# Two of five tiles of attention probabilities turned over memory blocks instead of on TensorE

## The edit

Tiles 3 and 4 of a step's probabilities (BY_DMA = 2) are no longer turned by TensorE. When all four heads are scaled, SyncE stores both tiles of all heads (512 KB) to HBM and loads them back in four parts with 32 x 32 blocks in place, in runs of 128 bytes. VectorE turns the blocks of one tile in one instruction into a buffer in SBUF, from which ScalarE makes the upper part, and VectorE (tile 3) or GpSimd (tile 4) the lower part. One of the two buffers of the key blocks moves to the constants. The orders of all engines are changed. The diff, cut (SyncE, TensorE, ScalarE, VectorE and GpSimd in this order; for each its functions, then the part of its body around the new work; the orders of the other parts and the pieces of weights are left out):

```diff
+BY_DMA = 2
+ON_PE = KT + 1 - BY_DMA
...
-        key_blocks = [lora_bt[:].rearrange("p c n -> p (c n)"), down[:, 0:L]]
+        key_blocks = [lora_bt[:].rearrange("p c n -> p (c n)"), const[:, C_KEY:C_KEY + L]]
...
+        probs_turned = key_order_at
+        prob_blocks = down[:, 0:BY_DMA * QW]
+        prob_rows = nc.dram_tensor("prob_rows", (P, REP * BY_DMA * P), F32, kind="Internal").ap()
...
+            def store_probs(s):
+
+                sp.wait_ge(p_scaled, s.count(REP, REP))
+                if (s - 1).real:
+                    sp.wait_ge(probs_loaded, (s - 1).count(64, 64))
+                sp.dma_start(prob_rows.rearrange("p (h n) -> p h n", h=REP),
+                             probs[:, s.slot, :, ON_PE * P:NK]).then_inc(probs_stored, 16)
+
+            def load_probs(s):
+
+                sp.wait_ge(probs_stored, s.count(16, 16))
+                if (s - 1).real:
+                    sp.wait_ge(p_blocks_turned, (s - 1).count(BY_DMA, BY_DMA))
+                else:
+                    sp.wait_ge(up_done, 2 * CH)
+                rows = prob_rows.rearrange("(a x) (g n) -> x g a n", x=BLOCK, n=P)
+                for j in range(P // BLOCK):
+                    part = slice(j * BLOCK, (j + 1) * BLOCK)
+                    sp.dma_start(prob_blocks[part, :].rearrange("x (g a c) -> x g a c", a=P // BLOCK, c=BLOCK),
+                                 rows[:, :, :, part]).then_inc(probs_loaded, 16)
...
                 fetched = i + 3
+                if i.real:
+                    store_probs(i)
+                    load_probs(i)
                 if i.at == -1:
                     wait_weights(sp, 0, IN_PIECES)
                     sp.dma_start(w_raw[:, 0:REP * HID], w_o[0]).then_inc(w_loaded, 16)
+                if i.real and i.batch == 1 and i.group + 1 < HK:
+                    wait_weights(sp, i.group, PIECES)
                 if fetched.real:
                     store_keys(fetched)
-                    load_keys(fetched)
                 if i.real and i.batch == 1 and i.group + 1 < HK:
-                    wait_weights(sp, i.group, PIECES)
                     sp.dma_start(w_raw[:], w_qkv[i.group + 1]).then_inc(w_loaded, 16)
                 if i.real and i.batch == NB - 2 and i.group + 1 < HK:
                     wait_weights(sp, i.group + 1, IN_PIECES)
                     sp.dma_start(w_raw[:, 0:REP * HID], w_o[i.group + 1]).then_inc(w_loaded, 16)
+                if fetched.real:
+                    load_keys(fetched)
...
+                if k < ON_PE:
+                    pe.wait_ge(p_lo, s.count(ON_PE, k + 1))
+                else:
+                    pe.wait_ge(p_lo_turned, s.count(BY_DMA, k + 1 - ON_PE))
...
                     kv_projection(ahead)
+                if i.real:
+                    turn_probs(i, 0)
+                    turn_probs(i, 1)
                 if i.at == -2:
                     lora_up(1)
-                if i.real:
-                    turn_probs(i, 0)
-                    turn_probs(i, 1)
                 if after.real:
                     scores(after, 0)
                     scores(after, 1)
+                if ahead.real:
+                    q_projection(ahead)
                 if i.real:
                     weigh_values(i, 0)
-                    turn_probs(i, 2)
-                if ahead.real:
-                    q_projection(ahead)
+                    weigh_values(i, 1)
                 if i.at == -2:
                     turn_residual()
                 if i.real:
-                    weigh_values(i, 1)
-                    turn_probs(i, 3)
+                    turn_probs(i, 2)
                 if after.real:
                     scores(after, 2)
+                    scores(after, 3)
                 if i.real:
                     weigh_values(i, 2)
-                if after.real:
-                    scores(after, 3)
-                if i.real:
-                    turn_probs(i, 4)
+                if ahead.real:
+                    turn_new_key(ahead)
                 if before.real:
                     out_projection(before)
                 if ahead.real:
-                    turn_new_key(ahead)
                     turn_queries(ahead)
                 if i.real:
                     weigh_values(i, 3)
                     weigh_values(i, 4)
...
-                act.wait_ge(p_turned, s.count(5, k + 1))
+                if k < ON_PE:
+                    act.wait_ge(p_turned, s.count(ON_PE, k + 1))
+                else:
+                    act.wait_ge(p_blocks_turned, s.count(BY_DMA, k + 1 - ON_PE))
                 act.wait_ge(pv_done, s.count(5, k - 1))
-                nc.scalar.activation(pt_hi[:, (s.at + k) % 2, :], turn_ps[:, k % 2, :], ACT.Copy).then_inc(p_hi, 1)
+                nc.scalar.activation(pt_hi[:, (s.at + k) % 2, :], turn_ps[:, k % 2, :] if k < ON_PE else probs_turned[:],
+                                     ACT.Copy).then_inc(p_hi, 1)
...
-                if i.real:
-                    split_probs(i, 2)
                 if in_used:
                     split_weights(i.group + 1, 2, i + 2)
-                if i.real:
+                    split_weights(i.group + 1, 3, i + 2)
+                if i.real:
+                    split_probs(i, 2)
                     split_probs(i, 3)
-                if ahead.real:
-                    use_q(ahead)
                 if i.at == -2:
                     keep_residual((4, 6))
+                if ahead.real:
+                    use_q(ahead)
                 if after.real:
                     exponentials(after, 2)
                 if i.real:
                     split_probs(i, 4)
+                if in_used:
+                    split_weights(i.group + 1, 4, i + 2)
+                    split_weights(i.group + 1, 5, i + 2)
                 if after.real:
                     exponentials(after, 3)
...
+            def lo_turned_probs(s, k):
+                dve.wait_ge(p_hi, s.count(5, k + 1))
+                slot = (s.at + k) % 2
+                nc.vector.tensor_tensor(pt_lo[:, slot, :], probs_turned[:], pt_hi[:, slot, :].bitcast(F32),
+                                        ALU.subtract).then_inc(p_lo_turned, 1)
+
+            def turn_prob_blocks(s, k):
+                if k == ON_PE:
+                    dve.wait_ge(probs_loaded, s.count(64, 64))
+                if s.at or k > ON_PE:
+                    dve.wait_ge(p_lo_turned, s.count(BY_DMA, k - ON_PE))
+                nc.vector.transpose(probs_turned[:].rearrange("p (h n) -> p h n", h=REP),
+                                    prob_blocks.rearrange("p (h t n) -> p t h n", h=REP, t=BY_DMA)[:, k - ON_PE]
+                                    ).then_inc(p_blocks_turned, 1)
...
-                    lo_probs(i, 3)
+                    turn_prob_blocks(i, 3)
+                    lo_probs(i, 2)
                 if after.real:
                     mask_scores(after, 2)
-                    mask_scores(after, 3)
-                if ahead.real:
-                    newton(ahead, slice(0, REP), q_guessed, q_newton, q_scale_ready)
                 if i.at == -2:
                     mask_keys(range(NB // 2, NB))
+                if i.real:
+                    lo_turned_probs(i, 3)
+                    turn_prob_blocks(i, 4)
                 if after.real:
                     invert_sum(after, 2)
-                if i.real:
-                    lo_probs(i, 4)
+                    mask_scores(after, 3)
+                if ahead.real:
+                    newton(ahead, slice(0, REP), q_guessed, q_newton, q_scale_ready)
                 if after.real:
                     invert_sum(after, 3)
...
+            def lo_probs(s, k):
+                pool.wait_ge(p_hi, s.count(5, k + 1))
+                slot = (s.at + k) % 2
+                nc.gpsimd.tensor_tensor(pt_lo[:, slot, :], probs_turned[:], pt_hi[:, slot, :].bitcast(F32),
+                                        ALU.subtract).then_inc(p_lo_turned, 1)
...
+                if i.real:
+                    lo_probs(i, 4)
                 if after.real:
                     scale_probs(after, 2)
                     scale_probs(after, 3)
                 if ahead.real:
                     lo_keys(ahead)
```

More of the change, by code:

```diff
@@ L228, in program @@
         keys_stored, keys_loaded = sem("keys_stored"), [sem("keys_loaded0"), sem("keys_loaded1")]
+        probs_stored, probs_loaded, p_blocks_turned, p_lo_turned = (
+            sem("probs_stored"), sem("probs_loaded"), sem("p_blocks_turned"), sem("p_lo_turned"))
         blocks_turned, keys_hi, keys_lo = sem("blocks_turned"), sem("keys_hi"), sem("keys_lo")
@@ L298, in load_keys @@
                 elif s.at == 1:
-                    sp.wait_ge(up_done, 2 * CH)
+                    sp.wait_ge(keys_ordered, 1)
                 else:
@@ L388, in turn_queries @@
                 if (s - 2).real:
-                    pe.wait_ge(p_lo, (s - 2).count(5, 4))
+                    pe.wait_ge(p_lo, (s - 2).count(ON_PE, 2))
                 else:
```

(116 more changed lines are left out.)

## The computation

```python
x = x + lora(x, A, B, ids)                                 # 8 batches x 128 tokens x 512
q = rope(rmsnorm(x @ Wq.T, q_w), pos)                      # 32 heads of 128
k, v = rope(rmsnorm(x @ Wk.T, k_w), pos), x @ Wv.T         # 8 heads of 128
k_all = concatenate([k_cache[block_table], k])             # 512 + 128 keys
v_all = concatenate([v_cache[block_table], v])
scores = einsum('bqhd,bkhd->bhqk', q, repeat(k_all, 4)) / sqrt(128)
probs = softmax(where(valid, scores, -1e30))
o = einsum('bhqk,bkhd->bqhd', probs, repeat(v_all, 4))
out = x + o @ Wo
```

## Where the time went without the edit

| quantity | before |
|---|---|
| time, median of 3 runs | 1143.51 us |
| time of the profiled execution | 1141.41 us |
| its span | 1139.6 us |
| TensorE busy (weight loads beside it) | 97% (85%) |
| VectorE, ScalarE, GpSimd busy | 80%, 67%, 65% |
| granted TensorE clock, mean | 0.993 |
| DMA queue of SyncE; of GpSimd's gather, share of 16 engines | 20.7%; 9.7% |
| chain that ended last, TensorE's share | 93% |
| landing of a 64 KB key load after its issue | 2.5 us |
| VectorE's block transpose of 128 x 512 | 0.70 us |
| ScalarE's upper part of a tile of probabilities | 0.59 us |
| ScalarE's exponential of one head, with its sum | 0.92 + 0.19 us |
| ScalarE's squares and logarithm of the queries, start to end in one step | 1.8 us (513.35 to 515.12) |

### Profiler output for the unedited kernel

The page is one execution under the profiler, slowest core; times in us unless marked ns, Lnnn a source line. Parts: engine busy times, 40 slices in busy tenths (PEclk is TensorE's granted clock), DMA queues, the critical chain, the costliest instruction groups (busy, mean ns, idle before and its releaser), DMA issues.

```text
span 1139.6 us, 20496 instructions
## 1 busy us (share of the span) xinstructions
PE 1103.6 (97%) x6464; PEld 964.2 (85%) x6464; DVE 912.2 (80%) x2664; ACT 758.0 (67%) x2144; POOL 739.8 (65%) x845
## 2 busy tenths in 40 slices
PE   4789999999999999999999999999999999999997
PEld 2578888888888888888888888888888888888885
DVE  8778788877878878887888788787787878878784
ACT  3376676666767667666767667676676766676663
POOL 7675666665767567576676667666676756766651
PEclk9799999999999999999999999999999999999999
DMA  6224223233233323332232422424224322322220
GB/s 230 66 56 128 59 56 112 61 107 75 56 106 95 92 61 79 87 115 55 74 103 49 128 67 46 112 69 117 56 66 112 103 74 66 92 67 66 65 66 28
DMA packets 184588, 94.65 MB, mean 83 GB/s; under 512 B 138016, under 2 KB 171424, under 8 KB 182560
## 3 DMA queue, kind: packets, MB, share of 16 engines
q1 hardware_dynamic: 175264, 59.78, 20.7%
q0 software_dynamic: 9216, 33.56, 9.7%
HBM read 74.44 MB, written 18.87 MB: 82 GB/s over the span
## 4 chain that ended last, share of the span: by engine, by line
PE 93%; DVE 2%; ACT 1%; DMA 1%; issue 1%; POOL 0%; SPq 0%; POOLq 0%; DVEq 0%; ACTq 0%
PE score_ps L405 19%; PE proj_ps L339 13%; PE proj_ps L341 13%; PE proj_ps L340 13%; PE turn_ps L419 12%; PE o_ps L339 7%; PE o_ps L341 6%; PE o_ps L340 6%; PE turn_ps L394 2%; PE score_ps L385 1%; PE turn_ps L462 0%; DMA kv_raw<-kv,rows_now 0%; PE score_ps L451 0%; DVE pt_lo L726 0%; DMA key_rows<-kv_raw 0%
## 5 line engine op out<-in xcount | busy, mean ns | idle before, releaser
L983 POOL TENSOR_SCALAR probs<-probs,row_inv 128x640 f32<-128x640 f32 x256 | 208.1, 816 | 236.6 <-DVE row_inv L748 236.4
L564 ACT ACTIVATE probs<-probs,row_bias,inv_rms 128x640 f32<-128x640 f32 x256 | 235.3, 919 | 86.0 <-DVE row_bias L743 85.5
L559 ACT ACTIVATE pt_hi<-turn_ps 128x512 fp32r<-128x512 f32 x320 | 188.5, 590 | 155.1 <-PE turn_ps L419 155.1
L726 DVE TENSOR_TENSOR pt_lo<-turn_ps,pt_hi 128x512 fp32r<-128x512 f32 x320 | 216.6, 682 | 36.3 <-ACT pt_hi L559 31.9
L736 DVE CUSTOM_DVE_ANT_0 probs<-score_ps,mask 128x640 f32<-128x640 f32 x256 | 209.0, 816 | 9.0 <-PE score_ps L405 1.2
L339 PE MATMUL proj_ps<-wqkv_hi,xt_hi 128*128 128x256 f32 (+1 forms) x512 | 179.7, 351 | 7.1 <-DVE xt_lo L840 7.1
L419 PE MATMUL turn_ps<-const,probs 128*128 128x128 f32 x1280 | 181.5, 272 | 1.4 <-POOL probs L983 1.2
L341 PE MATMUL proj_ps<-wqkv_hi,xt_lo 128*128 128x256 f32 (+1 forms) x512 | 173.9, 340 | 0.0
L340 PE MATMUL proj_ps<-wqkv_lo,xt_hi 128*128 128x256 f32 (+1 forms) x512 | 172.3, 337 | 0.0
L419 PEld LDWEIGHTS turn_ps<-const,probs 128*128 128x128 f32 x1280 | 152.9, 140 | 20.4 <-POOL probs L983 1.4
L339 PE MATMUL o_ps<-pt_hi,v_hi 128*128 128x512 f32 x320 | 132.9, 415 | 6.4 <-DVE pt_lo L726 5.2
(11 more groups left out here) (108 smaller groups left out, 2342.2 us busy)
## 6 DMA issues: line engine op xcount, KB each, us to landing
key_rows<-kv_raw SPq DMA_DIRECT2D x64, 256.0 KB, 2.6
w_raw<-w_qkv SPq DMA_DIRECT2D x7, 1536.0 KB, 6.9
lora_bt<-key_rows SPq DMA_DIRECT2D x128, 64.0 KB, 2.5
down<-key_rows SPq DMA_DIRECT2D x128, 64.0 KB, 2.5
w_raw<-w_o SPq DMA_DIRECT2D x8, 1024.0 KB, 5.3
out<-acc SPq DMA_DIRECT2D x8, 256.0 KB, 2.2
probs<-x_t SPq DMA_DIRECT2D x2, 512.0 KB, 4.9
probs<-x_t SPq DMA_DIRECT2D x1, 1024.0 KB, 10.5
```

Source lines behind the costliest of these rows:

```text
L559: nc.scalar.activation(pt_hi[:, (s.at + k) % 2, :], turn_ps[:, k % 2, :], ACT.Copy).then_inc(p_hi, 1)
L564: nc.scalar.activation(row, row, ACT.Exp, bias=row_bias[:, s.slot, h:h + 1], scale=inv_rms[:, s.slot, h:h + 1], accum_out=row_sum[:, s.slo ...
L726: nc.vector.tensor_tensor(pt_lo[:, slot, :], turn_ps[:, k % 2, :], pt_hi[:, slot, :].bitcast(F32), ALU.subtract).then_inc(p_lo, 1)
L983: nc.gpsimd.tensor_scalar(row, row, row_inv[:, s.slot, h:h + 1], 1.0, ALU.mult, ALU.mult).then_inc(p_scaled, 1)
```

## Expected

The prediction took the ring through HBM, 17.3 us against 16.84 before, to set the step: about 0.46 us more in 64 steps, 29 us, plus 2 or 3 at the end, gave 1175 us, range 1098 to 1205.

## Measured

The edit cost 12.9% of the run time.

The changed kernel takes 1290.06 us (median of 4 runs, 1288.72 to 1291.85); the kernel before took 1142.72 us beside it. The ratio is 1.129, with a 95% interval of 1.127 to 1.131: 147 us slower, or 2.3 us in each of 64 steps.

What follows compares the result with a forecast made beforehand.

Steps and rivals of the forecast that it cites:

- this ring: From one step's store of probabilities through loads and next softmax to the next store: 17.3 us, setting the step.
- TensorE needs about 15.94 us for a step without eight of its transposes: TensorE's step of 16.84 us, less eight transposes worth about 0.9 us; if alone binding, 58 us back in 64 steps.
- the 0.9 us forecast for them: TensorE's weight loader: eight of 20 block transposes per step leave, taking 0.90 us with them.
- The 16.84 us: Step of the kernel before, in SyncE's queue: (544.87 - 426.97) / 7, the base for TensorE's new step.
- The store takes 3.2 us: Store of probabilities until its loads: twice the bytes of the key store, which took 2.66 us; estimated 3.2.
- The loads take 5.5 us and the gather adds 0.5: Four loads with twice the key loads' bytes: estimated 5.5 us, plus 0.5 where the gather shares the engines.
- The ring closes through ScalarE's split of tile 4, GpSimd's lower part and its two scalings: End of the ring, before the next store: split 0.6 us, lower part 1.3, two scalings 1.6.
- VectorE's new work fits in its idle time: VectorE per step: two added transposes, less one lower part of 0.68 us, fit in its idle time.
- the 1100 that the prediction named for TensorE as the limit: Other side: store and loads take 7.2 us, ring closes in 15.3, about 1100 us; faster by over 0.2%: 0.40.
- The sum: All terms around the ring, from store and loads to scalings and handovers: 17.3 us, more than 16.84 before.
- where 0.46 was forecast: Loss per step from the ring against the kernel before: about 0.46 us, 29 us in 64 steps.

## Review

### Why the prediction was wrong

The main cause of the outcome is that each step waits for a round trip of its own probabilities through HBM, and that the next step's round trip can't begin before the end of this one. With loads that fetched the rows stored a step earlier, and all work and all transfers kept, the kernel took 1151.9 us (one run) instead of 1290.1. (Nothing waits for these loads any more, so the 138 us hold what the gather of keys and values adds to them as well.)

The prediction had this ring. The step of it that failed is the size of the loads in it, the share of the gather above all: 6.0 us were forecast and 7.70 measured.

- TensorE needs about 15.94 us for a step without eight of its transposes: near. With the wait for the store gone and VectorE's small instructions moved, a step in which TensorE was busy throughout lasted 16.08 us. But the eight transposes were worth less than the 0.9 us forecast for them. The 16.84 us that it was taken off is a mean with steps in which weights are split; the kernel before adds an output projection every 16.72 us in most of its other steps, so 0.64 us came back. VectorE's additions of it in the kernel before:

```profile
501.77 0.69 DVE L752 TENSOR_TENSOR acc<-proj_ps,acc 128x512 f32<-128x512 f32 x1 [0.74 <-PE proj_ps L341]
...
518.49 0.69 DVE L752 TENSOR_TENSOR acc<-proj_ps,acc 128x512 f32<-128x512 f32 x1 [0.75 <-PE proj_ps L341]
```

- The turned blocks run in a ring, from the store of one step to the store of the next, that sets the step: right. Nearly half of the chain is the store, the issue and the landing of the loads, and in one step of the changed kernel, read from its trace from end to end, TensorE is not in it.
- The store takes 3.2 us: right, 3.24 in that step.
- The loads take 5.5 us and the gather adds 0.5: this is the step that failed. From the first issue to VectorE's transpose they took 7.66 us in the step that was read and 7.70 on average over 60 steps. In a step where no gather ran they took 5.90, so their own size was nearly met, and 7.69 in the step before it, with the gather. No row stood behind the 0.5 us; the gather adds 1.8 us by these two steps. With a gather of 128 bytes for each row instead of 4 KB the loads took 6.40 us on average, the step fell by as much as they did, and the kernel took 1214.4 us (one run).
- The ring closes through ScalarE's split of tile 4, GpSimd's lower part and its two scalings: not quite. VectorE's branch is 0.37 us longer, because two small instructions for the queries' scale last 0.84 and 0.65 us beside GpSimd's work instead of 0.17. Moved to where GpSimd is idle, they gave 21.7 us back (1268.4 us), and the ring closed as forecast. The part from VectorE's transpose to the next store came out at 7.98 us on average against 8.1 all the same, in part by luck: the squares and the logarithm took 1.60 us in the step that was read where 1.8 were forecast.
- VectorE's new work fits in its idle time: right in part. With the ring open and nothing else changed the kernel took 1152 us, not the 1100 that the prediction named for TensorE as the limit (58 us off the time before is 1086), and VectorE held 27% of the chain. With the small instructions moved too, it took 1133.6 us: the steps in which no engine made lower parts of weights lasted 16.13 us on average, so the added work and bytes fit there; the others lasted 17.58.
- The sum: 17.3 us was forecast for the ring and 18.74 measured in the step that was read, with the loads 1.66 us over their terms and all others together 0.22 under theirs. Over 60 steps the mean was 19.08: 3.40 for the store, 7.70 for the loads and 7.98 for the rest, where 3.2, 6.0 and 8.1 were forecast. So the loads hold 1.70 of the 1.78 us that a step lasted beyond the forecast, and with it nearly all of the 115 us between 1175 and 1290. Each step lost 2.3 us against the kernel before, where 0.46 was forecast. VectorE waited for the loads in 55 of the 64 steps, so what lengthens them is paid in the step.

### What to carry to other kernels

Before work is taken off the busiest engine and given to a path with a long latency, follow the program order of every engine from the end of that path back to its start: if the next round can't start before the last one has ended, its whole latency is a floor for the step, however idle the engines are. Size such a path with every other transfer that runs at that moment, and break the loop by letting a round fetch what an earlier one made. (The run that did so weighed tiles of the step before; a kernel that keeps the result must weigh these tiles one step later, and none such was built.) Only moving the work to the end of the step can make a longer loop of handovers: with tiles 3 and 4 behind the softmax the kernel took 1486 us.

### What was not expected of the hardware

In two neighbouring steps, loads of 512 KB in runs of 128 bytes took 5.90 us from issue to use alone, and 7.69 us beside a gather of 512 KB from another queue. The Trainium skill ("DMA: Bandwidth & Descriptors", Rules for kernel authors) says that transfers of different issuers run on the same 16 engines and interleave; the trace agrees.

VectorE instructions that read 4 elements of each partition in SBUF lasted 0.84 and 0.65 us beside GpSimd's work, 0.14 and 0.18 us where GpSimd was idle. A subtraction of 128 x 512 with both inputs in SBUF lasted 1.79 us beside GpSimd's subtraction and 0.68 us where GpSimd was idle. VectorE's block transpose of 128 x 512 stayed at 0.71 us.
